# Pairwise bilinear interaction: the limit on stores under way goes from two to three

### What is the reference?

```python
i_idx, j_idx = jnp.triu_indices(nf, k=1)
v_i = feature_emb[:, i_idx, :]      # (2048, 496, 64) from (2048, 32, 64)
v_j = feature_emb[:, j_idx, :]
proj = jnp.einsum('bpd,pde->bpe', v_i, bilinear_W)   # bilinear_W (496, 64, 64)
return proj * v_j
```

### What was edited?

The constant that limits the stores under way is 3 instead of 2. It is used in SyncE's loop alone: store s now waits for store s - 3 rather than s - 2.

```diff
     STAGES = 16
-    IN_FLIGHT = 2
+    IN_FLIGHT = 3
     FIRST_WS = 2
```

### Where does the old version spend its time?

One profiled execution on the slowest core, in us unless ns is written; L12 is line 12 of the kernel. 1 busy time (PEld: TensorE's weight loads), 2 busy tenths in 40 slices (PEclk: granted clock), 3 DMA queues, 4 the chain that ended last, 5 costly groups with the idle time before them and its releaser, 6 DMA issues.

```text
span 124.2 us, 1362 instructions; the slowest of 8 cores (121.2 to 124.2 us)
## 1 busy us (share of the span) xinstructions
PE 81.9 (66%) x440; PEld 39.1 (32%) x440; DVE 79.2 (64%) x188; ACT 26.5 (21%) x97; POOL 0.7 (1%) x6
## 2 busy tenths in 40 slices
PE   0005799999999999999999999999983000000000
PEld 0002244544454445445544544454430000000000
DVE  0000449999999999999999999999998000000000
ACT  4002103352243224323422332242200000000000
POOL 2000000000000000000000000000000000000000
PEclk9999999999999999999999999999999555555555
DMA  2999999999896899999989999959998999999994
GB/s 36 278 300 328 338 322 309 311 353 436 338 368 240 368 384 338 348 355 333 363 307 366 358 348 338 355 212 409 343 350 325 353 345 361 348 350 348 353 368 179
DMA packets 6343, 40.85 MB, mean 329 GB/s; under 512 B 704, under 2 KB 704, under 8 KB 5824
## 3 DMA queue, kind: packets, MB, share of 16 engines
q1 hardware_dynamic: 6336, 40.77, 92.4%
HBM read 8.26 MB, written 32.51 MB: 328 GB/s over the span
## 4 chain that ended last, share of the span: by engine, by line
DVE 47%; PE 17%; DMA 10%; issue 2%; SPq 1%; DVEq 0%
DVE stage L245 47%; PE slot L210 14%; DMA x_sb<-x 10%; PE turn_bank L196 3%; SPq L135 1%; DVEq L99 0%; SPq L132 0%
## 5 line engine op out<-in xcount | busy, mean ns | idle before, releaser
L245 DVE TENSOR_TENSOR stage<-slot,x_sb 128x448 f32<-128x448 f32 (+12 forms) x188 | 79.2, 498 | 16.5 <-PE slot L210 16.3
L210 PE MATMUL slot<-w_raw,xT 64*128 64x448 f32 (+12 forms) x376 | 71.7, 494 | 1.9 <-ACT xT L178 0.9
L210 PEld LDWEIGHTS slot<-w_raw,xT 64*128 64x128 f32 x376 | 32.5, 190 | 26.4 <-issue 10.0
L176 ACT COPY xT<-turn_bank 128x128 f32<-128x128 f32 x32 | 8.5, 266 | 60.8 <-PE turn_bank L196 60.7
L196 PE MATMUL turn_bank<-ident,x_sb 128*128 128x128 f32 x64 | 14.3, 309 | 10.6 <-DMA x_sb<-x 10.6
L196 PEld LDWEIGHTS turn_bank<-ident,x_sb 128*128 128x128 f32 x64 | 6.6, 145 | 28.1 <-issue 23.4
L177 ACT COPY xT<-turn_bank 64x128 f32<-64x128 f32 x32 | 8.4, 263 | 0.4
L178 ACT COPY xT<-turn_bank 64x128 f32<-64x128 f32 x32 | 8.2, 258 | 0.4
L176 ACT ACT_TABLE_LOAD x1 | 1.3, 1283 | 0.7 <-PEq L286 0.7
L162 POOL TENSOR_SCALAR_AFFINE_SELECT ident<-ident 128x128 f32<-128x128 f32 x1 | 0.3, 294 | 0.2 <-POOL ident L160 0.2
L160 POOL MEMSET ident<- 128x128 f32 x1 | 0.2, 206 | 0.3 <-POOLq L286 0.3
## 6 DMA issues: line engine op xcount, KB each, us to landing
out<-stage SPq DMA_DIRECT2D x32, 992.0 KB, 5.9
x_sb<-x SPq DMA_DIRECT2D x4, 1024.0 KB, 13.3
w_raw<-w SPq DMA_DIRECT2D x8, 496.0 KB, 20.0
```

Of the source, the lines that this page charges most:

```text
L176: nc.scalar.copy(stacked[:, 0:ROWS], turn[:, 0:ROWS])
L210: nc.tensor.matmul(slot[number % SLOTS][:, half * BANK:half * BANK + (q - p) * E], stacked[half * D:(half + 1) * D, g * ROWS:(g + 1) * ROW ...
L245: done = nc.vector.tensor_tensor(stage[:, s % STAGES, a * E:(a + q - p) * E].rearrange("b (p e) -> b p e", e=E), slot[number % SLOTS][:, h ...
```

### What were the times without the change?

| what | value |
|---|---|
| time, median of 3 runs (lowest, highest) | 125.52 us (125.24, 125.53) |
| the profiled execution: its time, its span on the slowest core | 125.93 us, 124.2 us |
| spans of the cores | 121.2 us (core 7) to 124.2 us (core 6) |
| busy TensorE, VectorE, ScalarE in the span | 81.9, 79.2, 26.5 us |
| busy share of the 16 DMA engines, over the span | 92.4% |
| bytes from and to memory | 8.26 MB read, 32.51 MB written, 328 GB/s |
| one store, median from issue to landing (32 stores of 992 KB) | 5.9 us |
| first and last store issued, core 6 | 18.2 us, 119.2 us |

### What was expected?

The prediction took the kernel to be bound by byte transfer from about 14 us on; 40% of 4.0 us idle DMA time, 1.6 us, would come back: 125.5 - 1.6 = 123.9 us, range 122.1 to 126.0.

### Faster or slower?

New time over old: 1.0092, so slower.

The kernel became slower by 0.9%: 126.5 us (126.34 to 126.90, 6 runs) against 125.5 us (125.24 to 125.81, 6 runs), ratio 1.0092, interval 1.0061 to 1.0123. The profiled execution took 126.51 us; its slowest core spans 124.7 us.

A forecast was written before the change was run, and what follows sets the result against it.

The forecast's parts named there:

- Where the engines run dry: On core 6, the slowest, in dips between 30 and 96 us, 4.0 us of idle transfer time; none in the drain.
- a third store fills it: In the dips, a third store gives DMA engines that finish their parts early about 2.9 us more of work.
- What filling them is worth: Of the 4.0 us idle in core 6's dips, 40% comes back, 1.6 us.
- where one DMA engine lags all the time, its own queue sets the end and the others merely rest earlier: In the stores, a reason why not all 4.0 us of idle time come back; no size of its own.
- The way to the other side that the prediction named: Memory serves cores less evenly; the slowest loses more in the drain (1.0 us) than dips return: 126.3 us; slower 0.19.

### Why was the prediction wrong?

The prediction said faster, 123.9 us, in a range of 122.1 to 126.0; the kernel took 126.5 us against 125.5 before.

The main cause of the measured outcome: with three stores under way the 16 DMA engines of a core are no longer brought back together, and the store that ends last waits for the one or two engines that are behind. A store lands in 16 parts, one for each DMA engine, and the time from its first part to its last is called the spread here. With the limit of two, the parts of a store land within 1.3 us of each other; with three, within 3.7 us (mean over eight cores, late stores). The mean part of the last store even landed earlier (121.1 us against 121.6), but its last part landed at 122.8 us against 122.0, and on the even cores, which set the time, at 123.9 against 122.4. At the end of the slowest core the DMA share reads 0.40, 0.15, 0.10, 0.04 in four successive microseconds.

**Where the engines run dry was right, and that a third store fills it.** The DMA share of 0.78 in 36 to 42 us and 0.75 in 78 to 84 us became 1.00 and 0.96.

**What filling them is worth was mis-sized: 4.0 us of idle engine time were counted at 40%, 1.6 us.** They gave about 0.5 us, by which the mean part of the last store landed earlier. A store's packet took 341 ns before and 365 ns after in 42 to 96 us, as a mean over the cores, and the rate of the slowest core moved from 344 to 347 GB/s, 0.9% of 54 us. All eight cores write at about 353 GB/s when their engines are full (349 to 356 in 102 to 108 us before the change), and that is a share of the memory, not what the engines can do: at the end of the kernel before, core 6 moved 460 and 421 GB/s at full share, in 120 to 122 us, when the other seven, each counted from its own first instruction, had ended or were ending (spans of 121.2 to 122.7 us). An engine at rest was therefore no lost capacity; it let the others, the laggards of its own core among them, go faster. In the tail after the change a share of 0.40 moved 167 GB/s, 418 GB/s for a full set of engines.

The Trainium skill, page "DMA: Bandwidth & Descriptors", section "Measured (HBM→SBUF, 128 partitions, SWDGE, issued from GpSimd)", says that its high single-core figures hold with the pair's other core idle, and that with both cores of a memory domain streaming each gets roughly half of the domain, about 358 GB/s. The trace agrees, for stores: 353 GB/s with all cores at work, 421 to 460 with the others ending; whether one core alone is bound so cannot be told from two microseconds.

**The step that failed outright: "where one DMA engine lags all the time, its own queue sets the end and the others merely rest earlier" was taken for something that only takes from the gain of a deeper limit.** Engines that rest are what keeps the laggard close. With the old limit a laggard that is 2 to 3 us behind is waited for, and it catches up within two stores. Without the wait, the lag stays until the end and most of it is paid there, by one or two engines that have parts left to move: the mean spread is 3.6 us at store 29 and still 2.6 at the last store, against 0.8 with the limit of two. Two runs bear on it from both sides. With three under way for 24 stores and two for the last 8, the spread went from 3.0 to 1.0 us, and the ratio from 1.0092 to 1.0038; on the even cores the engines rested at the switch (core 0: share 0.67, 274 GB/s) while the odd cores ran faster (core 1: 368 to 377 GB/s), so that part of the debt was paid there. With two for 24 stores and three for the last 8 the ratio was 0.9986 (0.9961 to 1.0012) and the spread stayed at 1.2 us: the deeper limit makes no lag, it only keeps what something else has made.

**What makes the laggards was not looked for.** The prediction gave no cause for the engines' differences. With two under way the spread bulges behind the transfers on queue 8, taken here for TensorE's instructions: three 16 KB packets in a core, of 0.9 to 1.8 us, at about 37 to 41, 57 to 60 and 77 to 80 us. With three under way and the compute ended at step 16, one of them is left in the time of the stores, the spread stops at about 2.6 us, and nothing is lost (ratio 0.9986, 0.9950 to 1.0021), though a gain from the missing compute was not measured apart. With all instructions kept, but the second half's operations narrowed to one pair, the three packets are back and so is the loss (1.0104, 1.0062 to 1.0145), although VectorE's busy time fell from 79.2 to 50.8 us. So the loss comes with the second half's instructions and does not need their operands at full width. That it is the packets, and not the execution of these instructions, is only argued, and so is how they do it to the size seen: 4.4 and 5.2 us of instruction packets between 35 and 95 us (cores 1 and 0 of the changed kernel) stand against lags of 3 to 4 us, and 1,280 more instructions on GpSimd, with six more packets of 8 KB in the time of the stores, did not raise the late spread above 3.7 us, which speaks against the packets. Which DMA engine takes a packet is not recorded in the trace, so what makes the laggards stays open.

The Trainium skill, page "Runtime: NRT & Kernel Launch", section "Instruction fetch mechanics", says that the sequencer refills its instruction memory in 16 KiB blocks over its own DMA queue, at a cost it calls mostly hidden. The trace agrees with the block (16,384 bytes, queue 8), and for TensorE's own work with the cost: it is busy 5.97 of the 6 us from 36 to 42, in which the first of them falls. For the stores it was not hidden in the kernel before, if the bulges of the spread behind the packets are theirs.

**The way to the other side that the prediction named came close in time, 126.3 us, but by luck, not by its mechanism.** It expected the memory to serve the cores less evenly in the drain, at 1% less rate, 1.0 us, and more than the dips give back; 126.3 us comes out of that only if they give back 0.2 us. Over the stores the rate did not fall (even cores 347 to 351 GB/s in 42 to 118 us before, 348 to 350 after), and the mean part of the last store landed 0.9 us later on the even cores than on the odd ones, against 0.7 before. What became uneven is the engines within a core, more so in the even cores (spread 4.3 us at store 22) than in the odd ones (3.0).

Four under way (ratio 1.0129, 1.0071 to 1.0186) is not clearly worse than three: from three on the limit hardly waits for a laggard.

### What carries over to other kernels?

In this kernel the limit on the transfers under way is also what keeps the DMA engines of a core in step. Before it is raised, look at the rate beside the share: if the rate at a full share is what the cores get when they divide the memory, dips in the share are worth little, and the lag that nobody waits for any more is paid in the last transfer. The landings of a transfer's 16 parts show that lag at a glance. In this kernel's last eight stores, where the spread did not grow, the deeper limit was harmless (ratio 0.9986).

### What was not expected of the hardware?

Bringing instructions takes 0.3% of the DMA engines' time by the profile of the changed kernel (0.2% and 0.1%), and yet with the second half's instructions the end of this kernel moves by 1%. One packet of 16 KB takes 0.9 to 1.8 us, where a store's packet takes about 0.35 us; that these packets are the cause is not shown. The even cores fall further behind than the odd ones in each run with three under way in the first 24 stores (in the changed kernel the last part of store 31 at 123.9 against 121.8 us); no run here shows why.
